# A transformer layer on eight cores: order of the loads, fill of the last head steps, second LayerNorm by halves of a row, transposes two blocks behind

## What was changed

Stage 1: `xin` has eight buffers instead of three. The halves of block 0 are loaded by SyncE and ScalarE; all other blocks by GpSimd's queue, in one order with the parts of Wv and Wqk; the constants are loaded once eight blocks are normalised. Stage 2: heads 0 to 14 keep four units of fill for their last step; K tile 1 runs ahead of the suffix sums; `head_out` of half 0 moves into the next head. Stage 3: `x1s[0]` and `x1s[1]` are loaded during heads 14 and 15, `x1s[2]` once `wo[3]` has landed; `wo[2]` and `wo[3]` are issued after the third step's sums of the last head; the LayerNorm output, its maximum and its rounding go by halves of a row, the scaling moves from ScalarE to VectorE, and transposes run two blocks behind. Stages 4 and 5: `xqfm` is laid out by halves, so that the second w2 piece is loaded when the first half of w13 is done; the `ot` loads wait for 24 quantised tiles.

```diff
-    m += [("K", _h, 1), ("K", _h, 3)]          # (K, h, 1) now ahead of ("S", ...)
-WO = [(0, 0), (0, 1), (1, 0), (1, 1), (0, 2), (0, 3), (1, 2), (1, 3)]
+WO = [(0, 0), (0, 1), (1, 0), (1, 1), (0, 2), (1, 2), (0, 3), (1, 3)]
+WO_SCALE = [7, 9] + WO_DONE[2:]
...
     if h < H - 1:
-        upto = [k * total // FILL for k in range(FILL + 1)]
+        upto = [k * (total - 4) // FILL for k in range(FILL + 1)] + [total]
...
-    x1s = [place(f"x1s{i}", (148 + 8 * i) * KIB, D, F32) for i in range(3)]
+    x1s = [place(f"x1s{i}", o * KIB, D, F32) for i, o in enumerate((148, 164, 156))]
...
     def sync_program(sy):
-        for e in range(4):
-            sy.dma_start(xin[0][:, e * 512:e * 512 + 512], xt_d[0:128, e * 512:e * 512 + 512]
-                         ).then_inc(d_x0[e], 16)
-        for b in range(1, NB):
-            if b >= 3:
-                sy.wait_ge(a_xh, b - 2)
-            ...
-            sy.dma_start(xin[b % 3][:], xt_d[b * 128:(b + 1) * 128, :]).then_inc(d_x[b % 3], 16)
-
-        sy.wait_ge(p_pj, last_index("K", H - 1) + 1)
-        for tc in range(2):
-            sy.dma_start(x1s[tc][:], xt_d[tc * 128:(tc + 1) * 128, :]).then_inc(d_xr[tc], 16)
-        sy.wait_ge(p_s, H * NS)
+        sy.dma_start(xin[0][:, 0:1024], xt_d[0:128, 0:1024]).then_inc(d_x0[0], 16)
+        sy.wait_ge(a_xh, 8)
+        ...                                     # identf, masks, nw
+        sy.wait_ge(p_pj, last_index("K", H - 2) + 1)
+        sy.dma_start(x1s[0][:], xt_d[0:128, :]).then_inc(d_xr[0], 16)
+        sy.wait_ge(p_s, (H - 1) * NS)
+        sy.wait_ge(g_sum, 2 * acc_count((H - 1) * NS + 1, 0))
+        sy.dma_start(x1s[1][:], xt_d[128:256, :]).then_inc(d_xr[1], 16)
+        sy.wait_ge(d_wo[3], 16)
         sy.dma_start(x1s[2][:], xt_d[256:384, :]).then_inc(d_xr[2], 16)
...
-        sy.wait_ge(p_f, 2 * NT)
+        sy.wait_ge(v_q, 24)                     # ahead of the ot loads
...
     def gpsimd_program(g):
+        def load_x(b):
+            if b >= 8:
+                g.wait_ge(a_xh, b - 7)
+            g.dma_start(xin[b % 8][:], xt_d[b * 128:(b + 1) * 128, :]).then_inc(d_x[b % 8], 16)
+        ...
         g.dma_start(identb[:], id_d[:]).then_inc(d_constb, 16)
-        for q in range(4):
+        load_x(1)
+        for q in range(3):
+            load_wv0(q)
+        load_x(2)
+        load_wv0(3)
+        load_x(3)
+        load_x(4)
         g.dma_start(wqk[0][:], wqk_d[0]).then_inc(d_wqk[0], 16)
-        g.wait_ge(p_pj, 8)
+        for b in range(5, NB):
+            load_x(b)
         g.dma_start(wqk[1][:], wqk_d[1]).then_inc(d_wqk[1], 16)
...
             for k in range(4):
                 column_sums(h, k)
+                if h == H - 1 and k == 2:
+                    g.wait_ge(p_pj, last_index("K", h) + 1)
+                    g.dma_start(wo[2][:], wo_d[2]).then_inc(d_wo[2], 16)
+                    g.dma_start(wo[3][:], wo_d[3]).then_inc(d_wo[3], 16)
...
+            if t == LAST_OF_HALF[0]:
+                g.wait_ge(p_f, 2 * t + 2)
+                load_w2(0, 0, 1)
         g.wait_ge(p_f, 2 * NT)
-        load_w2(0, 0, 1)
         load_w2(0, 1, 1)
...
     def tensor_program(t):
         for n, (tc, e) in enumerate(WO):
             output(n, DC - 1 if n < 4 else 0, DC)
-            if 1 <= tc < NQB - 1 and n + 1 == WO_DONE[tc]:
-                transposes2(tc - 1)
+            if tc >= 2 and n + 1 == WO_DONE[tc]:
+                transposes2(tc - 2)
...
-                    if ti == 0 and x == 0 and c == 7:
+                    if (ti, x, c) == (0, 0, 3):
                         transposes2(NQB - 2)
-                    if ti == 1 and x == 1 and c == 7:
-                        transposes2(NQB - 1)
+                    if (ti, x, c) == (1, 1, 2):
+                        transposes2(NQB - 1, (0,))
+                    if (ti, x, c) == (1, 1, 12):
+                        transposes2(NQB - 1, (1,))
...
     def scalar_program(s):
+        s.dma_start(xin[0][:, 1024:2048], xt_d[0:128, 1024:2048]).then_inc(d_x0[1], 16)
...
-            s.activation(yb[:], x1s[tc % 3][:], AF.Identity, bias=nmr[tc % 2],
-                         scale=rstd[tc % 2]).then_inc(a_y, 1)
-            s.wait_ge(v_s1, tc + 1)
-            s.activation(yb[:], yb[:], AF.Copy, scale=s1[tc % 2]).then_inc(a_z, 1)
+            for u in range(2):
+                s.activation(yb[:, u * 1024:u * 1024 + 1024], x1s[tc % 3][:, u * 1024:u * 1024 + 1024],
+                             AF.Identity, bias=nmr[tc % 2], scale=rstd[tc % 2]).then_inc(a_y, 1)
...
     def vector_program(v):
         def round_row(tc):
-            v.wait_ge(a_z, tc + 1)
             if tc >= 2:
                 v.wait_ge(p_t2, 2 * tc - 2)
-            v.tensor_scalar(xq[tc % 2][:], yb[:], MAGIC, MAGIC, op0=ADD, op1=SUB).then_inc(v_xqr, 1)
+            for u in range(2):
+                y = yb[:, u * 1024:u * 1024 + 1024]
+                v.drain()
+                v.tensor_scalar(y, y, s1[tc % 2], MAGIC, op0=MUL, op1=ADD)
+                v.drain()
+                v.tensor_scalar(xq[tc % 2][:, u * 1024:u * 1024 + 1024], y, MAGIC, None,
+                                op0=SUB).then_inc(v_xqr, 1)
```

More of the change, by code:

```diff
@@ L51 @@
 for _h in range(H):
-    m = []
+    m = [("K", _h, 1)]
     if _h % 4 == 0:
         m.append(("S", _h // 4, 0))
-    m += [("K", _h, 1), ("K", _h, 3)]
+    m.append(("K", _h, 3))
     if _h < H - 1:
@@ L89, in fill_counts @@
     if h < H - 1:
-        upto = [k * total // FILL for k in range(FILL + 1)]
+        upto = [k * (total - 4) // FILL for k in range(FILL + 1)] + [total]
     else:
         own = 2 * UNITS["K"]
-        upto = [k * own // 3 for k in range(3)] + [own + k * (total - own) // 8 for k in range(9)]
-    return [upto[k + 1] - upto[k] for k in range(FILL)] + [0]
+        upto = [k * own // 3 for k in range(3)] + [own + k * (total - own) // 8 for k in range(9)] + [total]
+    return [upto[k + 1] - upto[k] for k in range(NS)]
 def acc_count(K, half):
@@ L161, in build_program @@
     mx1 = cols[:, 10:11]
+    mx2 = cols[:, 76:78]
     s1 = [cols[:, 12 + i:13 + i] for i in range(2)]
@@ L181, in build_program @@
     wqk = [place(f"wqk{i}", (148 + 8 * i) * KIB, 2 * D, BF16) for i in range(2)]
[L182 to L187, removed]
+    qf = [place(f"qf{i}", (164 + 8 * i) * KIB, TQ, BF16) for i in range(2)]
+    kf = [place(f"kf{i}", (166 + 8 * i) * KIB, T, BF16) for i in range(2)]
+    pvu = [place(f"pvu{i}", (178 + 2 * i) * KIB, 512, F32) for i in range(2)]
+    csum2 = place("csum2", 182 * KIB, 512, F32)
+    cnt = place("cnt", 170 * KIB, 512, F32)
     rz = [place(f"rz{i}", (184 + 2 * i) * KIB, 512, F32) for i in range(2)]
@@ L194, in build_program @@
     zlo = [place(f"zlo{i}", (199 + 2 * i) * KIB, 512, BF16) for i in range(2)]
-    xin = [place(f"xin{i}", (68 + 8 * i) * KIB, D, F32) for i in range(3)]
+    xin = [place(f"xin{i}", o * KIB, D, F32)
+           for i, o in enumerate((68, 76, 84, 132, 140, 178, 186, 194))]
     xhat = [place(f"xhat{i}", (92 + 4 * i) * KIB, D, BF16) for i in range(2)]
@@ L234, in build_program @@
     d_constb = sem("d_constb")
-    d_x = [sem(f"d_x{i}") for i in range(3)]
+    d_x = [sem(f"d_x{i}") for i in range(8)]
     d_wv0 = [sem(f"d_wv0{i}") for i in range(4)]
     d_wv = sem("d_wv")
-    d_x0 = [sem(f"d_x0{i}") for i in range(4)]
+    d_x0 = [sem(f"d_x0{i}") for i in range(2)]
     d_wqk = [sem(f"d_wqk{i}") for i in range(2)]
@@ L259, in build_program @@
     a_y = sem("a_y")
-    a_z = sem("a_z")
     a_r = sem("a_r")
@@ L278, in build_program @@
     v_rs2 = sem("v_rs2")
-    v_s1 = sem("v_s1")
     v_xqr = sem("v_xqr")
@@ L329, in sync_program @@
     def sync_program(sy):
-        for e in range(4):
-            sy.dma_start(xin[0][:, e * 512:e * 512 + 512], xt_d[0:128, e * 512:e * 512 + 512]
-                         ).then_inc(d_x0[e], 16)
-        for b in range(1, NB):
-            if b >= 3:
-                sy.wait_ge(a_xh, b - 2)
[L336 to L339, removed]
-            sy.dma_start(xin[b % 3][:], xt_d[b * 128:(b + 1) * 128, :]).then_inc(d_x[b % 3], 16)
-        sy.wait_ge(p_pj, last_index("K", H - 1) + 1)
-        for tc in range(2):
-            sy.dma_start(x1s[tc][:], xt_d[tc * 128:(tc + 1) * 128, :]).then_inc(d_xr[tc], 16)
-        sy.wait_ge(p_s, H * NS)
+        sy.dma_start(xin[0][:, 0:1024], xt_d[0:128, 0:1024]).then_inc(d_x0[0], 16)
+        sy.wait_ge(a_xh, 8)
+        sy.dma_start(identf[:], id_d[:]).then_inc(d_const, 16)
+        sy.dma_start(masks[:], mask_d[:]).then_inc(d_const, 16)
+        sy.dma_start(nw[:], nw_d[:]).then_inc(d_const, 16)
+        sy.wait_ge(p_pj, last_index("K", H - 2) + 1)
[4 more added lines that the diff above has]
+        sy.wait_ge(d_wo[3], 16)
         sy.dma_start(x1s[2][:], xt_d[256:384, :]).then_inc(d_xr[2], 16)
@@ L350, in sync_program @@
             if tc + 3 < NQB:
-                sy.wait_ge(a_y, tc + 1)
+                sy.wait_ge(a_y, 2 * tc + 2)
                 sy.wait_ge(d_sp[tc % 3], 16 * (tc // 3 + 1))
```

(90 more changed lines are left out.)

## The computation

```python
def attn(x, Wq, Wk, Wv, Wo):                      # B=4, T=2048, D=2048, 16 heads of 128
    q, k, v = (x @ Wq, x @ Wk, x @ Wv)            # reshaped to heads
    scores = einsum('bthd,bshd->bhts', q, k) * tril(ones((T, T)))   # masked scores are 0, not -inf
    return einsum('bhts,bshd->bthd', softmax(scores / T ** 0.5), v).reshape(B, T, D) @ Wo

def quant(x):                                      # one scale for each row
    s = 127.0 / clip(max(abs(x), axis=-1), 1e-05)
    return clip(round(x * s), -128, 127) / s

def ffn(x, w13, w2, norm_w):                       # hidden 5632
    x1, x3 = split(quant(x) @ w13.T, 2)
    return quant(rmsnorm(square(relu(x1)) * x3, norm_w)) @ w2.T

x = x + attn(layernorm(x), Wq, Wk, Wv, Wo)
x = x + ffn(layernorm(x), w13, w2, norm_w)
```

## Where the time went without the edit

| what | value |
|---|---|
| time, median of 3 runs | 1853.29 us (1849.89 to 1855.72) |
| profiled execution, its own time | 1850.28 us |
| profiled execution, span of the slowest core | 1848.7 us (cores 1838.0 to 1848.7) |
| TensorE busy | 1756.0 us (95%) |
| VectorE busy | 808.9 us (44%) |
| ScalarE busy | 412.3 us (22%) |
| GpSimd busy | 436.3 us (24%) |
| DMA moved | 155.01 MB, mean 84 GB/s |

### Profiler output for the unedited kernel

The page is one execution under the profiler, slowest core; times in us unless marked ns, Lnnn a source line. Parts: engine busy times, 40 slices in busy tenths (PEclk is TensorE's granted clock), DMA queues, the critical chain, the costliest instruction groups (busy, mean ns, idle before and its releaser), DMA issues.

```text
span 1848.7 us, 25806 instructions; the slowest of 8 cores (1838.0 to 1848.7 us)
## 1 busy us (share of the span) xinstructions
PE 1756.0 (95%) x8588; PEld 822.8 (45%) x8756; DVE 808.9 (44%) x1233; ACT 412.3 (22%) x596; POOL 436.3 (24%) x468
## 2 busy tenths in 40 slices
PE   3889999999999999969999999999999998999999
PEld 2444444444444444424444444444444443444444
DVE  3653554444444457757732222222222258581001
ACT  2443333333333333412221111111111110000000
POOL 0003444444344445600012222222222211000000
PEclk9999999999999999979999999999999999999999
DMA  9532113111311133383254344374343419469321
GB/s 220 169 93 49 24 24 69 24 26 33 73 30 24 24 69 69 80 196 136 92 104 79 69 84 76 69 135 88 71 87 72 71 21 166 107 139 167 93 86 46
DMA packets 27487, 155.01 MB, mean 84 GB/s; under 512 B 3296, under 2 KB 3552, under 8 KB 12768
## 3 DMA queue, kind: packets, MB, share of 16 engines
q0 software_dynamic: 12672, 102.80, 31.5%
q1 hardware_dynamic: 14688, 50.56, 8.0%
HBM read 239.36 MB, written 16.78 MB: 139 GB/s over the span
## 4 chain that ended last, share of the span: by engine, by line
PE 87%; DMA 6%; DVE 2%; issue 2%; ACT 2%; DVEq 1%; POOL 0%; SPq 0%; ACTq 0%; POOLq 0%
PE PS L712 32%; PE PS L521 17%; PE PS L745 15%; PE PS L510 10%; PE PS L668 5%; PE PS L637 3%; DMA xin<-xt 3%; DMA wo<-wo 2%; PE PS L606 1%; PE PS L608 1%; DMA w2s<-w 1%; ACT xhat L786 1%; PE PS L572 0%; PE PS L653 0%; PE PS L561 0%
## 5 line engine op out<-in xcount | busy, mean ns | idle before, releaser
L712 PE MATMUL PS<-xqfm,slab 128*128 128x512 bf16 x2759 | 605.4, 379 | 3.0
L712 PEld LDWEIGHTS PS<-xqfm,slab 128*128 128x128 bf16 x2816 | 275.5, 98 | 331.9 <-issue 0.6
L521 PE MATMUL PS<-lnx,wqk 128*128 128x512 bf16 x1505 | 347.8, 379 | 1.4
L745 PE MATMUL PS<-w2s,arena 128*128 128x512 bf16 x1380 | 305.6, 381 | 8.8 <-DMA w2s<-w 7.1
L1043 DVE TENSOR_TENSOR ut<-PS,rt 128x512 f32<-128x512 f32 x88 | 60.9, 692 | 409.9 <-PE PS L712 409.9
L510 PE MATMUL PS<-wv_sb,lnx 128*128 128x512 bf16 x998 | 231.7, 381 | 2.0 <-DMA wv_sb<-wv 0.6
L521 PEld LDWEIGHTS PS<-lnx,wqk 128*128 128x128 bf16 x1536 | 149.3, 98 | 170.8
L463 POOL TENSOR_TENSOR sqacc<-sqacc,sq 128x512 f32<-128x512 f32 x86 | 108.4, 1260 | 464.8 <-ACT sq L829 464.8
L745 PEld LDWEIGHTS PS<-w2s,arena 128*128 128x128 bf16 x1408 | 138.3, 98 | 175.9 <-issue 12.3
L404 POOL TENSOR_TENSOR csum<-csum,eb 128x512 f32<-128x512 f32 (+3 forms) x112 | 126.3, 1128 | 273.1 <-ACT eb L807 271.5
L807 ACT ACTIVATE eb<-PS 128x1024 bf16<-128x1024 f32 x192 | 154.9, 808 | 93.5 <-DVE PS L958 72.4
(11 more groups left out here) (114 smaller groups left out, 1177.4 us busy)
## 6 DMA issues: line engine op xcount, KB each, us to landing
slab<-w POOLq DMA_DIRECT2D x44, 1024.0 KB, 8.4
w2s<-w POOLq DMA_DIRECT2D x16, 1408.0 KB, 20.6
wqk<-wqk POOLq DMA_DIRECT2D x16, 1024.0 KB, 8.3
xin<-xt SPq DMA_DIRECT2D x15, 1024.0 KB, 10.1
wo<-wo POOLq DMA_DIRECT2D x4, 2048.0 KB, 16.8
x1s<-xt SPq DMA_DIRECT2D x8, 1024.0 KB, 5.2
x1sp<-x1s SPq DMA_DIRECT2D x8, 1024.0 KB, 4.3
ot<-x1sp SPq DMA_DIRECT2D x32, 256.0 KB, 5.3
```

Of the source, the lines that this page charges most:

```text
L521: ins = t.matmul(bank(pb), wqk[a % 2][:, w0 + c * 128:w0 + c * 128 + 128], lnx[:, c * T + b * 512:c * T + b * 512 + 512], start=(c == 0), ...
L712: ins = t.matmul(bank(b0 + x), slab[fb % 4][:, x * D + c * 128:x * D + c * 128 + 128], xqfm[:, c * TQ + hf * 512:c * TQ + hf * 512 + 512], ...
L745: ins = t.matmul(bank(b), arena[:, f * TQ + hf * 512 + j * 128:f * TQ + hf * 512 + j * 128 + 128], w2s[slot][:, (f % 11) * 512:(f % 11) * ...
```

## A guess before measuring

The prediction took TensorE, 95% busy, as the bound, so only its idle and slow-clock time could be won. Gains of 12 + 3 + 18 + 9 = 42 us, less 4 us, gave 1815 us, range 1803 to 1832.

## On the chip

Run time went down by 2.9%.

The kernel takes 1794.31 us after the change (median of 4 runs; three lie within 1794.21 to 1794.39) against 1854.24 us before (median of 4, 1849.89 to 1855.72). The ratio is 0.9714, with a 95% interval of 0.963 to 0.9798. The two profiled executions took 1850.28 and 1794.39 us, with spans of 1848.7 and 1792.6 us, so the traces account for 56 us. The fourth run of after, 1819.12 us, and five runs of the later sessions, 1908 to 2108 us, had a lower clock on cores of one die; the median of after counts the first (without it 1794.22 us), and every time of an experiment leaves the others out.

What follows compares the result with a forecast made beforehand.

Steps and rivals of the forecast that it cites:

- Head steps: In the head steps, four matmuls kept for each head's last step hide about 3 us of 11.7 us of waits for exponentials.
- 4 us taken off for waits that reappear: Deduction of 4 us for waits reappearing at the next resource, most likely in the first stage between VectorE and ScalarE.
- First stage: Before the first scores: load order and eight buffers bring block 0 about 4 us sooner and remove two later waits; about 12 us.
- Wo product: In the Wo stage, earlier wo loads, transposes two blocks behind and a recovered clock together gain 18 us.
- w2: In w2, one earlier load and later ot loads cover a 7.1 us wait, with 2 us from the clock; together 9 us.
- The way to a slower kernel: x on GpSimd's queue at w13 slab pace: 19 loads take 160 us, first stage ends about 33 us later, 1856 us.

## Looking back

### Why the prediction was right in direction and too small

The change took 59.9 us off the median (1854.24 to 1794.31 us), because it removed TensorE's idle and slow-clock time at four places: 11.8 us ahead of the first scores, 17.3 us in the head steps, 18.6 us in the Wo product and 9.5 us in w2, with 1.1 us given back in w13. These make the 56.1 us between the two traces; the rest is that the profiled execution before ran 4 us under its median. The forecast of 1815 us came from 42 us of gains less 4. Of the 21 us that it missed, 14.3 stand in the head steps, 2.9 in the 4 us taken off, 3.0 in the base, and under 1 us in the other three terms together.

**Head steps, forecast 3 us: the step that failed.** The prediction took four units of fill in the last step of a head to hide 3 us of the 11.7 us that TensorE waited for exponentials. They gained 17.3 us. The path was right, the size was not: the term was mis-sized three times over. First, the wait for exponentials stood there 19 times, 15 of them in the last step of heads 0 to 14, just where the fill went; these 15 make 7.4 of the 11.7 us, and all of them are gone: 2.3 us in two waits of the last head is left. Second, a wait costs more than its idle time: behind 0.46 us of idle the next matmul came 0.63 us later than it could have, and the periods of heads 0 to 11 got 0.63 to 0.83 us shorter for one such wait each. Third, two other edits to the same steps were given no gain. VectorE's multiply moved out of the way of its sums: TensorE had waited 4.2 us, three times, for these sums in the late heads, and the head steps have no such wait now (one of 1.8 us stands at the start of the Wo product). And K tile 1 runs ahead of the suffix sums: the 1.1 us wait at the very first step is gone. In the whole head stage 15.9 us in 22 waits became 2.3 us in 2; the 13.6 us and 20 times 0.17 us make 17.0 of the 17.3 us.

By runs: with the fill alone put back the kernel took 1803.21 us (9.0 over 1794.2) and the head stage 9.8 us more; with the multiply alone put back 1798.6 to 1799.2 us (4 to 5) and 5.0 us more; with all the scheduling of the heads put back 1811.33 us (17.1 over), and the head stage, on the six cores without a slow-clock spell, 16.9 us more. So the main cause of the miss is the fill, worth 9.8 us of head stage where 3 were forecast. The order of K tile 1 was not tried by itself; about 1.3 us is inferred for it.

**4 us taken off for waits that reappear: wrong.** The forecast let 4 us of waits reappear at the next resource. They did not to that extent. The new wait for Wv, 4.1 us, and that for V tiles, 1.7 us, are inside a first stage that still gained 11.8 us, and only 1.1 us came back in w13, 1.0 us of it a wait for the last transposed block.

**First stage, forecast 12 us: right in size.** It gained 11.8 us on the slowest core, 8.9 on a middle one. The first transposes start at 14.21 us instead of 18.70 (4.5 us; forecast 4). The two long waits behind them, 7.2 and 6.7 us before and not the 4 to 5 of the forecast, became 3.4 and 2.6. The stage was said to stay bounded by 20 MB at 242 GB/s; that was no bound, since the DMA engines moved 275 GB/s from 25 to 50 us and 335 from 50 to 75. So the sum came out in part by luck. With x on its own queue beside the weights, but still with eight buffers, the first scores came 6.2 us later than after (6.8 by the medians of the cores), so at least half of the gain is the order across the two kinds of loads. The rest is the earlier first block and the buffers; they were not split. The Trainium skill, page "DMA: Bandwidth & Descriptors", section "Queues, rings and completion order", says that a DMA engine takes turns between the queues that have work. The run with two queues agrees: TensorE waited 12.9 us for three quarters of Wv while x for later blocks went beside them, against 4.1 us with one ordered queue. The kernel before had two queues as well and waited only 0.6 us for Wv: its three buffers held x back. So eight buffers need the order.

**Wo product, forecast 18 us: right.** It gained 18.6 us. TensorE's idle time there fell from 16.6 to 3.7 us (131.8 less 115.2 busy, 113.2 less 109.5 busy) and its busy time by 5.7 us for the same work, as the mean clock rose from 0.92 to 1.00. With the loads alone put back, the wait for `wo` was 4.6 us and the stage 7.4 us longer, and the 6.0 us wait for `xq` stayed away. The other 11.2 us are left to the lag of the transposes and what goes with it, by subtraction; no run took these back.

**w2, forecast 9 us: right.** It gained 9.5 us. With the second w2 piece alone back in the burst the stage was 8.0 us longer. TensorE waited not for that piece but for the one issued behind it, which landed 22.3 us behind its issue there and 13.1 in the kernel after. The later `ot` loads, which the prediction named beside it, are left with 1.5 us.

**The way to a slower kernel did not open.** It priced x on GpSimd's queue at the pace of the w13 slabs, 8.4 us for 1024 KB, and the present first stage at 127 us, where the slowest core's first scores start at 130.4. Once the weights were through, x moved there at 313 to 392 GB/s in most slices, about 3 us for 1024 KB; the weights, cast from f32 to bf16, moved at about 160. The slab's time was that of a casting load and said nothing of x.

**The base.** 3 us of the miss is not the kernel's: the sum was taken from the median of 1853.29 us, but the profiled execution took 1850.28, and runs of the kernel before in two later sessions gave 1848.1 and 1851.5 us.

### What to carry to other kernels

Count how often a wait stands in the trace and at which step: a small wait that recurs once a loop is worth its whole sum, and each time the tail of the matmul ahead of it besides, here 0.17 us. Keep a little independent work for the last step of a loop rather than share it out evenly; moving four matmuls there gave 9 us. Put work that nobody waits for behind the chain that somebody waits for. Where a load is waited for in a burst, take one piece out of the burst ahead of time: all behind it land sooner.

### What the runs showed of the hardware

Loads that do not cast ran twice as fast as casting ones by bytes written, on the same queue. By bytes read the two are about level, since 160 GB/s written as bf16 are 320 GB/s read as f32; whether the cast or the length of a row sets this was not tried. The kernel after, DMA from 14 to 60 us in 40 slices (all of it GpSimd's queue): 146 to 171 GB/s where Wv and Wqk are written as bf16, over 300 where x is written as f32.

```profile
GB/s 160 171 164 164 153 146 313 353 299 178 164 285 363 321 342 378 285 164 164 164 157 185 221 342 313 378 292 321 328 335 313 313 392 356 321 313 356 335 356 349
```

VectorE and GpSimd hold each other up on SBUF operands. VectorE's cast of 512 columns took 0.43 us with GpSimd idle, and 1.25 us where GpSimd's addition had started 0.18 us earlier; it ended 0.29 us behind that addition. It goes both ways: in the kernel after, VectorE's subtraction (two operands in SBUF) starts 0.09 us ahead of the same addition, at 673.73 us, and keeps its 0.69 us, while the addition takes 1.61 us instead of 1.14.

```profile
673.82 1.61 POOL L423 TENSOR_TENSOR csum<-cnt,eb 128x512 f32<-128x512 f32 x1 [2.99 <-ACT eb L823]
```

The Trainium skill, page "SBUF — State Buffer", section "SBUF: two separate sides", says that the two engines share a port pair, which VectorE uses in its two-port modes and with two inputs in SBUF, and which whoever starts first holds for the whole instruction. The trace agrees: a multiply of 0.78 us ahead of that cast lost the race and cost 2.41 us on the chain to TensorE.
